# Layer norms of a four-layer kernel spread over VectorE, ScalarE and GpSimd

**Profiler page.** One profiled execution on the slowest core, in us unless ns is written; L12 is line 12 of the kernel. 1 busy time (PEld: TensorE's weight loads), 2 busy tenths in 40 slices (PEclk: granted clock), 3 DMA queues, 4 the chain that ended last, 5 costly groups with the idle time before them and its releaser, 6 DMA issues.

```text
span 924.3 us, 11733 instructions
## 1 busy us (share of the span) xinstructions
PE 692.5 (75%) x2950; PEld 332.5 (36%) x2950; DVE 712.4 (77%) x1903; ACT 319.6 (35%) x651; POOL 337.4 (37%) x495
## 2 busy tenths in 40 slices
PE   4489468788968778976686877789877968866763
PEld 2234234344534344443232332333443434323241
DVE  8788675998898999698866676965898677778642
ACT  1023124445434534243232333452423333423410
POOL 3324222724624852274230533422751051421121
PEclk9589869989989987697686798998987768877855
DMA  6105420643552363126401131311251124211010
GB/s 177 51 24 166 131 52 34 215 90 115 178 120 59 102 190 87 58 102 192 87 2 57 58 131 64 92 35 58 91 157 60 49 102 143 70 58 41 2 63 26
DMA packets 72951, 82.91 MB, mean 90 GB/s; under 512 B 12700, under 2 KB 64676, under 8 KB 72868
## 3 DMA queue, kind: packets, MB, share of 16 engines
q1 hardware_dynamic: 68260, 80.91, 29.3%
q10 hardware_dynamic: 4608, 1.08, 0.6%
HBM read 48.01 MB, written 33.55 MB: 88 GB/s over the span
## 4 chain that ended last, share of the span: by engine, by line
PE 47%; DVE 35%; issue 10%; ACT 4%; POOL 2%; ACTq 1%; DVEq 1%; DMA 0%; POOLq 0%
DVE psS L1034 6%; PE psS L613 5%; PE psP L592 5%; PE psO L649 5%; DVE prob L1047 4%; PE psT L623 4%; DVE y_sb L1090 4%; DVE y L1090 3%; PE psO L635 3%; DVE mx L1034 3%; PE psP L579 3%; DVE y L1094 2%; PE psP L578 2%; PE psF L709 2%; PE psP L513 2%
## 5 line engine op out<-in xcount | busy, mean ns | idle before, releaser
L1034 DVE CUSTOM_DVE_ANT_0 psS<-psS,unlisted 128x256 f32<-128x256 f32 x448 | 176.2, 455 | 54.5 <-PE psS L613 38.8
L613 PE MATMUL psS<-Ks,Qs 96*128 96x256 bf16 (+1 forms) x512 | 114.9, 326 | 127.6 <-DVE mx L1034 126.0
L803 ACT ACTIVATE prob<-psT 128x512 f32<-128x512 f32 x288 | 157.2, 594 | 149.4 <-PE psT L623 130.9
L1047 DVE SCALAR_TENSOR_TENSOR prob<-prob,count_t 128x1024 f32<-128x1024 f32 x112 | 151.0, 1349 | 6.9 <-ACT prob L803 6.3
L1383 POOL CAST nm_parts<-nm 16x128 bf16<-16x128 f32 x32 | 13.7, 430 | 321.6 <-ACT nm L907 321.0
L613 PEld LDWEIGHTS psS<-Ks,Qs 96*128 96x128 bf16 x512 | 46.0, 104 | 206.2 <-DVE mx L1034 149.7
L623 PE MATMUL psT<-Qs,Ks 99*128 99x512 bf16 x288 | 102.8, 433 | 17.0 <-ACT prob L803 13.8
L1034 DVE DVE_READ_ACCUMULATOR2_ANT mx<- 128x1 f32 x512 | 71.9, 140 | 0.0
L649 PE MATMUL psO<-prob,V 128*17 128x512 f32 x448 | 64.8, 705 | 0.8 <-DVE prob L1047 0.8
L1369 POOL TENSOR_TENSOR qk<-qk,parts 128x1024 f32<-128x1024 f32 x15 | 45.5, 3036 | 39.2 <-ACTq L892 38.8
L1034 DVE CUSTOM_DVE_ANT_0 psS<-psS,mask_a 128x512 f32<-128x512 f32 x64 | 43.2, 711 | 17.2 <-PE psS L613 14.8
(11 more groups left out here) (208 smaller groups left out, 1325.6 us busy)
## 6 DMA issues: line engine op xcount, KB each, us to landing
stacks<-parts SPq DMA_DIRECT2D x32, 384.0 KB, 3.1
Qs<-stacks SPq DMA_DIRECT2D x32, 384.0 KB, 4.1
Ks<-stacks SPq DMA_DIRECT2D x32, 384.0 KB, 4.9
stacks<-parts SPq DMA_DIRECT2D x32, 256.0 KB, 2.4
xin<-in_xt SPq DMA_DIRECT2D x8, 512.0 KB, 5.2
x_spill<-x SPq DMA_DIRECT2D x8, 512.0 KB, 2.8
stacks<-parts SPq DMA_DIRECT2D x32, 128.0 KB, 1.8
x<-x_spill SPq DMA_DIRECT2D x8, 512.0 KB, 3.8
```

The lines of the kernel that those rows point to most:

```text
L613: pe.matmul(scores_at(t, wide), Qs[0:KR, h, t * P:(t + 1) * P], Ks[0:KR, h, 0:n], start=True, stop=True)\
L803: act.activation(prob_at(h, k, wide), psT[k % 2][:], ACT.Exp).then_inc(s_exp, each)
L1034: dve.tensor_tensor_reduce(s, s, mask[:, t, 0:n], 1.0, NEG, ALU.add, ALU.max, mx[:, (h // 4) % 2, h % 4, t:t + 1]).then_inc(s_max, 1)
L1047: dve.scalar_tensor_tensor(out=p, in0=p, scalar=-NEG, in1=by, op0=ALU.min, op1=ALU.mult).then_inc(s_wmul, 1)
```

**Timings so far.**

- time, median of 3: 936.11 us (926.29 to 987.93)
- profiled execution: 926.34 us, span 924.3 us
- PE busy: 692.5 us (75%)
- DVE busy: 712.4 us (77%)
- ACT busy: 319.6 us (35%)
- POOL busy: 337.4 us (37%)
- mean granted TensorE clock: 0.822
- chain that ended last: PE 47%, DVE 35%, issue 10%, ACT 4%
- DVE statistics (L1017) and aggregation (L1022): 11.2 + 11.2 + 6.1 us
- DVE additions of the norms (L1104, L1177): 11.0 + 11.1 us
- DVE accumulator read of a maximum (L1034): 140 ns
- DVE waiting for GpSimd's root (L1090): 14.1 us, 4 times
- ACT 128 columns with accumulator read (L852): 388 + 188 ns
- ACT copy of 512 columns (L920): 588 ns
- POOL root of one norm (L1398 to L1405), batch near 520 us: 517.12 to 522.98 us

**Computes.**

```python
def _L0_cond_ref(hidden, ...):                    # 256 -> 128 -> 256
    z = relu(einsum('bsh,bhk->bsk', hidden, Wd) + bd)
    y = hidden + einsum('bsk,bkh->bsh', z, Wu) + bu
    mu = mean(y, -1);  var = mean(square(y - mu), -1)
    return (y - mu) * rsqrt(var + EPS) * g + b
...
def _L3_cond_ref(hidden_states, ...):             # 256 -> 64 -> 256
    x = hidden_states + relu(hidden_states @ w1 + b1) @ w2 + b2
    mean = mean(x, -1);  var = mean(square(x - mean), -1)
    return (x - mean) * rsqrt(var + LN_EPS) * gamma + beta
...
x = x + _L0(x); x = x + _L1(x)    # pooling by a masked softmax
x = x + _L2(x)                    # attention, 16 heads, sparse or dense by batch
x = x + _L3(x)
```

**Modification.** The addition that closes the layer's product now runs tile by tile and leaves the row sums in `moments[:, 0]`; a small multiplication makes the negative means (row 1). ScalarE squares the rows with that mean as bias and accumulates (row 2), GpSimd makes the root (row 3) and the shift, mean times root (row 4), ScalarE scales and shifts the rows, and VectorE multiplies by gamma and adds the residual in one instruction each over all four tiles. The last layer's steps lie at 23, 24, 25, 28 and 29 where they were at 23, 24, 24.5, 26 and 27, GpSimd's root for it stands behind `residual` at slot 11, and the output's store and the loads of the last layer move from slot 12 to 14.

```diff
+            def squares(y, out, m, done):
+                for i in range(T):
+                    act.activation(out[:, i, :], y[:, i, :], ACT.Square, bias=m[:, 1, i:i + 1],
+                                   accum_out=m[:, 2, i:i + 1]).then_inc(done, 1)
+            def scaled(y, m, done):
+                for i in range(T):
+                    act.activation(y[:, i, :], y[:, i, :], ACT.Identity, bias=m[:, 4, i:i + 1],
+                                   scale=m[:, 3, i:i + 1]).then_inc(done, 1)
...
             def first_layers(b, t):                       # ScalarE
+                if t == 3:
+                    act.wait_ge(s_mean, b + 1)
+                    after(act, s_x2, T * b)
+                    squares(y_sb, x1, moments, s_square)
+                if t == 5:
+                    act.wait_ge(s_rstd, b + 1)
+                    scaled(y_sb, moments, s_norm)
...
             def last_layer(b, t):                         # ScalarE
                     if t == 10.5:
                         after(act, s_h3, b)
+                        after(act, s_square3, b * T)
...
+                if t == 25:
+                    act.wait_ge(s_mean3, b + 1)
+                    squares(y3, waste, moments3, s_square3)
+                if t == 28:
+                    act.wait_ge(s_rstd3, b + 1)
+                    scaled(y3, moments3, s_norm3)
...
-            def moments(y, st):
-                each_tile(lambda t: dve.bn_stats(st[:, t, :], y[:, t, :]), link)
-            def variances(st, m, done):
-                alone(dve, s_passed)
-                each_tile(lambda t: dve.bn_aggr(m[:, t, :], st[:, t, :]), lambda ins: ins.then_inc(done, 1))
...
-            def apply1(y, m, g):
-                each_tile(lambda t: dve.scalar_tensor_tensor(
-                    out=y[:, t, :], in0=y[:, t, :], scalar=m[:, t, 0:1], in1=g[:], op0=ALU.subtract, op1=ALU.mult), link)
-            def apply2(out, y, r, x, end):
-                each_tile(lambda t: dve.scalar_tensor_tensor(
-                    out=out[:, t, :], in0=y[:, t, :], scalar=r[:, t:t + 1], in1=x[:, t, :], op0=ALU.mult, op1=ALU.add), end)
+            def summed(y, psum, r, m, first):
+                for i in range(2):
+                    alone(dve, s_passed)
+                    ins = dve.tensor_tensor_reduce(y[:, first + i, :], psum[:, i * D:(i + 1) * D], r[:, first + i, :], 1.0, 0.0,
+                                                   ALU.add, ALU.add, m[:, 0, first + i:first + i + 1])
+                    if i == 0:
+                        ins.then_inc(s_dve, 1)
+                        seq.n += 1
+                link(ins)
             def first_layers(b, t):                       # VectorE
                 if t in (2, 2.5):
...
-                    link(dve.tensor_tensor(y, psP[1 - k][:], y, ALU.add))
+                    summed(y_sb, psP[1 - k], y_sb, moments, 2 * k)
                     dve.sem_inc(s_p_read[1 - k], 1)
-                if t == 3:
-                    moments(y_sb, stats)
-                if t == 3.5:
-                    variances(stats, mv, s_var)
-                if t == 5:
-                    dve.wait_ge(s_rstd, b + 1)
-                    apply1(y_sb, mv, g0_sb)
+                    if k == 1:
+                        dve.tensor_scalar(moments[:, 1, :], moments[:, 0, :], -1.0 / D, None, ALU.mult).then_inc(s_mean, 1)
                 if t == 6:
+                    dve.wait_ge(s_norm, (b + 1) * T)
+                    link(dve.tensor_tensor(y_sb[:], y_sb[:], bc(g0_sb[:], T), ALU.mult))
                     after(dve, s_pool, 2 * b)
                     dve.wait_ge(s_xbu, 2 * b + 2)
-                    apply2(x1, y_sb, rstd, x_sb, lambda ins: ins.then_inc(s_x1, 1))
+                    dve.tensor_tensor(x1[:], y_sb[:], x_sb[:], ALU.add).then_inc(s_x1, 1)
...                                                        # the last layer alike, with s_mean3 and s_norm3,
...                                                        # its product and addition at t == 29
-            def inverse(m, r, new, made, done, n):
-                pool.wait_ge(made, n)
-                link(pool.tensor_scalar(m[:, :, 1], m[:, :, 1], EPS, None, ALU.add))
...
+            def inverse(m, new, made, done, n):
+                pool.wait_ge(made, n * T)
+                v, r_ = m[:, 2, :], m[:, 3, :]
+                link(pool.tensor_scalar(v, v, 1.0 / D, EPS, ALU.mult, ALU.add))
...                                                        # first guess and three Newton steps as before
+                pool.tensor_tensor(m[:, 4, :], m[:, 1, :], r_, ALU.mult).then_inc(done, 1)
...
                     if t == 1 and f2:
                         shifted(b - 2)
-                    if t == 9 and f2:
-                        inverse(mv3, rstd3, newt3, s_var3, s_rstd3, b - 1)
+                    if t == 11 and f1:
+                        residual(b - 1)
+                    if t == 11 and f2:
+                        inverse(moments3, newt3, s_square3, s_rstd3, b - 1)
```

More of the change, by code:

```diff
@@ L197, in cond_resid @@
         y_sb = sb("y_sb", [P, T, D])
-        stats, mv, rstd = sb("stats", [P, T, 6]), sb("mv", [P, T, 2]), sb("rstd", [P, T])
+        moments, moments3 = sb("moments", [P, 5, T]), sb("moments3", [P, 5, T])
         x1 = sb("x1", [P, T, D])
@@ L248, in cond_resid @@
         newt, newt3 = sb("newt", [P, T]), sb("newt3", [P, T])
+        waste = fT[:].rearrange("p c s -> p (c s)").rearrange("p (t d) -> p t d", t=T)
         h3 = sb("h3", [A3 + 1, S])
-        stats3, mv3, rstd3 = sb("stats3", [P, T, 6]), sb("mv3", [P, T, 2]), sb("rstd3", [P, T])
         x2_dram = nc.dram_tensor("x2_spill", (B, S, D), F32, kind="Internal").ap()
@@ L282, in cond_resid @@
             "s_fT", "s_fTc", "s_x3p", "s_x3", "s_x3in", "s_bv", "s_bvo", "s_h3", "s_h3c", "s_y3", "s_out_sb", "s_out"))
-        s_x3lb, s_y3in = sem("s_x3lb"), sem("s_y3in")
-        s_var, s_rstd, s_var3, s_rstd3 = (sem(n) for n in ("s_var", "s_rstd", "s_var3", "s_rstd3"))
+        s_x3lb = sem("s_x3lb")
+        s_mean, s_square, s_rstd, s_norm = (sem(n) for n in ("s_mean", "s_square", "s_rstd", "s_norm"))
+        s_mean3, s_square3, s_rstd3, s_norm3 = (sem(n) for n in ("s_mean3", "s_square3", "s_rstd3", "s_norm3"))
         s_dve, s_pool_seq, s_vz = sem("s_dve"), sem("s_pool_seq"), sem("s_vz")
@@ L379, in unspill @@
                 sp.wait_ge(s_spill, w)
-                after(sp, s_y3in, 2 * b)
+                after(sp, s_mean3, b)
                 after(sp, s_x3lb, b)
@@ L446, in iteration @@
                             load_stack(b + 1, 0)
+                    if t == 13 and b + 3 < B:
+                        load_xt(b + 3)
+                    if t == 14:
                         if f2:
@@ L450, in iteration @@
                             load_f(b - 1)
-                    if t == 13 and b + 3 < B:
-                        load_xt(b + 3)
                     if t == 15 and p1:
@@ L1102, in first_layers @@
                     dve.wait_ge(s_y, 2 * b + k + 1)
-                    y = y_sb[:, 2 * k:2 * k + 2, :].rearrange("p t d -> p (t d)")
-                    link(dve.tensor_tensor(y, psP[1 - k][:], y, ALU.add))
+                    summed(y_sb, psP[1 - k], y_sb, moments, 2 * k)
                     dve.sem_inc(s_p_read[1 - k], 1)
-                if t == 3:
-                    moments(y_sb, stats)
-                if t == 3.5:
-                    variances(stats, mv, s_var)
-                if t == 5:
-                    dve.wait_ge(s_rstd, b + 1)
-                    apply1(y_sb, mv, g0_sb)
+                    if k == 1:
+                        dve.tensor_scalar(moments[:, 1, :], moments[:, 0, :], -1.0 / D, None, ALU.mult).then_inc(s_mean, 1)
                 if t == 6:
+                    dve.wait_ge(s_norm, (b + 1) * T)
+                    link(dve.tensor_tensor(y_sb[:], y_sb[:], bc(g0_sb[:], T), ALU.mult))
                     after(dve, s_pool, 2 * b)
                     dve.wait_ge(s_xbu, 2 * b + 2)
-                    apply2(x1, y_sb, rstd, x_sb, lambda ins: ins.then_inc(s_x1, 1))
+                    dve.tensor_tensor(x1[:], y_sb[:], x_sb[:], ALU.add).then_inc(s_x1, 1)
                 if t == 10:
@@ L1175, in last_layer @@
                     dve.wait_ge(s_y3, 2 * b + k + 1)
-                    y, r = (a[:, 2 * k:2 * k + 2, :].rearrange("p t d -> p (t d)") for a in (y3, x3))
-                    dve.tensor_tensor(y, psF[:], r, ALU.add).then_inc(s_y3in, 1)
-                    dve.wait_ge(s_y3in, 2 * b + k + 1)
+                    summed(y3, psF, x3, moments3, 2 * k)
                     dve.sem_inc(s_f_read, 1)
[L1180 to L1186, removed]
+                    if k == 1:
+                        dve.tensor_scalar(moments3[:, 1, :], moments3[:, 0, :], -1.0 / D, None, ALU.mult).then_inc(s_mean3, 1)
+                if t == 29:
+                    dve.wait_ge(s_norm3, (b + 1) * T)
+                    link(dve.tensor_tensor(y3[:], y3[:], bc(lg_sb[:], T), ALU.mult))
```

(32 more changed lines are left out.)

**Forecast.** The prediction took alternating waits between TensorE and VectorE as the bound: 167 us removed from VectorE, about 100 added, 67 relieved. Half, 34 us, reaches the end, less 6 for hand-offs: from 931 to 903 us, range 875 to 933.

**Effect.** The edit saved 2.7% of the run time.

The changed kernel took 903.88 us (median of 6 runs, 895.97 to 915.46); before took 932.0 us over its six runs. The ratio is 0.9733, with a 95% interval of 0.9676 to 0.979. The profiled execution took 915.46 us, span 913.6 us. Three of the six runs, the profiled one among them, were slow (granted clock 0.828 to 0.835 against 0.842 to 0.848), and the ratio goes by the fast ones, whose median is 897.85 us.

A forecast was written before the change was run, and what follows sets the result against it.

The forecast's parts named there:

- Main cause: In the attention slots, VectorE time spent on a layer norm mostly delays TensorE's next score product; VectorE relieved of 67 us.
- a half: Share of VectorE's 67 us relief taken as reaching the end of the kernel: 34 us.
- What VectorE was relieved of: On VectorE, 167 us of norm work removed and about 100 us added, a relief of 67 us.
- The adding passes: On VectorE, 64 passes like the masked maxima, 0.455 us each plus 0.14 us for the accumulator read: 38 us.
- Stretching of the new whole-tile product and addition: On VectorE beside GpSimd, perhaps 20 us, because fewer but longer instructions still meet GpSimd's work.
- The step that failed: ScalarE gets 128 operations of 256 columns, roughly 0.5 us each, 65 us on an engine busy 35%.
- The hand-offs: Longer hand-offs between engines give back 6 us, above all in the prologue and tail, where nothing overlaps them.
- The strongest counter-case: ScalarE, stuck behind GpSimd's root with exponentials queued, loses about 4 us in each of 16 norms, 64 us, ending near 960 us.
- The rival: The change's moved steps and loads, not VectorE's shorter norms, carry the gain: ratio 0.97 to 0.985; no chance given.

**Why the prediction was right, and where its steps missed.**

The forecast was 903 us, 3% below a starting point of 931 us, on the ground that the norms hold VectorE too long inside the attention slots. The kernel took 903.88 us against 932.0 us, a ratio of 0.9733 (0.9676 to 0.979).

**Main cause: VectorE's norm work holds back TensorE's score products, and the change shortens it.** VectorE's busy time fell from 712.4 to 635.9 us, and TensorE's wait for VectorE's maxima from 126.0 to 78.1 us. With the changed kernel's VectorE work kept and ScalarE's norm operations taken out altogether (no squares, centring or scaling), the time was 0.950 of before (0.9362 to 0.964): about 46 us of 925 for 81 us less of VectorE, a factor of 0.57 where the prediction took a half. The new places, worth about 8 us alone, are in these 46 us, and the interval reaches from 33 to 59 us, so the half is as good a figure. Cutting only the product and the addition into tile pieces again added 14.9 us of VectorE time, raised TensorE's wait for the maxima from 78.1 to 95.1 us and took about 15 us back.

**What VectorE was relieved of: predicted 67 us, measured 76.5 us.** The adding passes, with the read of their sums, were set at 38 us and took 29.7 us: in a row they start 0.35 us apart, and the read takes 82 ns, not 140. Stretching of the new whole-tile product and addition beside GpSimd was set at 20 us and was 8 us: 47.5 us for 32 instructions of 1.23 us. Some 8 us more came back in other groups, above all in the weighting of the exponentials. Two things make the stretching small. One is the number of instructions: cut into 128 pieces they were stretched by 17.7 us. The other, in the last layer, is the place: moved to the change's slots with GpSimd's root behind the residual, the old steps fell from 61 to 28 us. The Trainium skill, in "SBUF — State Buffer", section "Summary: rules for kernel authors", says that a VectorE instruction with two inputs in SBUF and a GpSimd instruction that reads SBUF exclude each other, the later one standing until the first is through. The trace agrees: a step of 0.47 us lasted up to 2.67 us before, while the addition with one input in PSUM stayed at 0.69 us. One such step in the trace of before, with what GpSimd did:

```profile
532.68 2.18 POOL L1374 TENSOR_TENSOR parts<-qk,parts 128x1024 bf16<-128x1024 f32 x1
532.80 2.34 DVE L1090 SCALAR_TENSOR_TENSOR y<-y,mv,lg_sb 128x256 f32<-128x256 f32 x1
```

**The step that failed: ScalarE's new work was taken as free of cost but for its waits.** The prediction put it at 65 us on an engine that is busy 35%, and ScalarE's busy time did rise by 62.9 us. But it took the cost to be hand-offs alone, 6 us. With ScalarE's norm operations kept but waiting neither for the sums nor for the root, and feeding nothing, the kernel took 0.9607 of before, median 890.89 us; with them gone 0.9501, median 871.37 us. Their mere presence costs 10 to 20 us. They stand ahead of exponentials in ScalarE's order, and the waits show it: TensorE's wait for exponentials was 13.8 us before, 31.6 us after, 29.4 us with the waits gone and 14.9 us with the operations gone. An average of 35% said nothing of what stands behind them.

**The hand-offs cost 7 to 12 us where the prediction took 6.** The 12 us are the difference between 0.9733 and 0.9607, the 7 us that between the medians at like granted clock, 897.85 and 890.89 us. Some of it lies where the prediction looked for it. TensorE's wait for the first normed rows, mostly in the prologue, was 16.8 us and fell to 10.1 us without the hand-offs. In the tail the way from the last addition to the store's issue is 11.3 us (898.6 to 909.87) against 9.5 us before (911.3 to 920.79). The strongest counter-case, 4 us lost in each of 16 norms, did not come: ScalarE waited 34.6 us in all for the root, 2.2 us a norm, and that wait and all other hand-offs together cost the end no more than 12 us.

So relief was larger than predicted (46 us instead of 34 us) and so was what was given back (about 22 us instead of 6 us); the two errors nearly cancel in the difference (24 against 28 us). That the forecast came within 1 us of the median is luck: its main mechanism was right, and its terms were off.

**The rival, that the moved steps and loads make the gain, explains about a third.** With the old norm and only the new places the ratio was 0.9912 (0.9871 to 0.9952); with GpSimd's root left where it was, 0.9909 (0.9842 to 0.9976).

**What the second half of the relief bought.** The old kernel with only whole-tile product and addition (centring and scaling left out, the old places, nothing put on ScalarE) took 888 and 890 us at granted clocks of 0.842 and 0.844, and 908 and 913 us at 0.824 and 0.829. The changed kernel took 896 to 898 us at 0.842 to 0.848, and 909 to 915 us at 0.828 to 0.835. So merging the steps gained by itself about what the whole change gained, or more. In the change, the per-row centring and scaling that stand in the way of merging went to ScalarE, and the price of that ate what the lighter statistics and the new places may have added. With two runs at either clock the sizes are uncertain.

Open: what the lighter statistics are worth by themselves, which no run shows, and how much of the differences is the clock's. The granted clock differs by kernel and between runs of one kernel, and TensorE's busy time for the same matmuls with it: 692.5 us at 0.822 before, 691.2 us at 0.830 in the changed kernel, 677.0 us at 0.844 with the whole-tile steps alone, 671.3 us at 0.861 without ScalarE's norm work. Whether the clock rose because TensorE waited less was not separated.

**What to carry to other kernels.**

Read the work moved to an idle engine by what stands behind it in that engine's order, not by the engine's busy share: here 63 us on an engine at 35% cost 10 to 20 us, and TensorE's wait for exponentials that came later doubled. Where an engine's instructions with both inputs in SBUF are far longer than their shortest, look at what GpSimd does at that moment; another slot can help as much as a cheaper instruction, as long as the wait for what it needs doesn't grow with it. And cut nothing into tiles that one instruction can do where the engine is on the path.

**What the hardware showed that I had not expected.**

- A VectorE product or addition of 256 columns took 0.42 us alone, one of 1024 columns 1.226 us. By these two, about 0.15 us of a duration doesn't grow with the columns. The Trainium skill, in "VectorE: DVE Perf Modes", section "The TRN2 errata — SBUF-src ops pay a fixed extra latency per instruction", speaks of such a fixed cost; the two sizes here agree. In a row, instructions overlap by part of it: four of 256 columns took 1.43 us, so a further instruction cost about 0.07 us ((1.43 - 1.226) / 3).
- The adding pass over 256 columns with its sum took 0.42 us, and the next began 0.35 us after it, as the last norm shows in the timeline after:

```profile
897.83 0.42 DVE L1112 CUSTOM_DVE_ANT_0 y<-psF,x 128x256 f32<-128x256 f32 x1 [2.36 <-PE psF L711]
898.18 0.08 DVE L1112 DVE_READ_ACCUMULATOR2_ANT moments<- 128x1 f32 x1
898.18 0.42 DVE L1112 CUSTOM_DVE_ANT_0 y<-psF,x 128x256 f32<-128x256 f32 x1
898.53 0.08 DVE L1112 DVE_READ_ACCUMULATOR2_ANT moments<- 128x1 f32 x1
```

  An addition that leaves the row sums thus costs little more than the plain one (29.7 against 22.1 us over all norms) and saves VectorE its pass of statistics and the aggregation (28.5 us), for which ScalarE now makes the squares.
- ScalarE's scaling of 256 columns out of SBUF took 589 ns, as long as its copy of 512 columns out of PSUM (586 ns). Four of the scalings in a row took 2.07 us, about 0.5 us each.
